# Four graph layers on eight cores: a new order for the first loads, the last edges and three masks

## The chip, the cores and the metric

The kernel runs on one Trainium2 chip, on all eight of its cores. Each core gets an eighth of the graphs and never talks to the others. The metric is the time of the slowest core in microseconds of device time. A profile of one execution shows every instruction of every core; unless a core is named, rows are of core 4, the slowest in that execution.

## The reference, cut to what matters

128 graphs of 64 nodes with 384 features pass through four graph layers. After each, `x = layernorm(x + layer(x, adj))`. The two layers that the change touches are the first and the last:

```python
# L0, two passes ("digcn")
u = einsum('bid,bjd->bij', h, h) / temper
a = softmax(u)
delta = a * adjacency_matrix
attn = delta / (sum(delta, -1) + 1e-10)
hl, hs, hr = h @ wl.T + b_l, h @ ws.T + b_s, h @ wr.T + b_r
ctx = (attn * upper) @ hl + diag(attn) * hs + (attn * lower) @ hr
h = relu(layernorm(ctx) * g + beta)
# L3, two passes ("relational")
u = u_left * (adj_tri + diag_mask) + u_right * adj_tri.T
delta_exp_u = exp(u) * adj
attention = delta_exp_u / (sum(delta_exp_u, 2) + 1e-10)
ctx = attention @ (h @ W_lin.T + b_lin)
h = relu(layer_norm(ctx) * ln_a + ln_b)
```

L1 and L2, between them, are attention layers with twelve heads. Everything is float32; a product of two float32 matrices is made as three products of split parts (high and low).

## The kernel before, in words

A core has 16 graphs. Two graphs (128 nodes) make one item, so a pass over the graphs has eight items. There are six passes: 0 and 1 (digcn), 2 and 3 (attention), 4 and 5 (relational). Items are numbered through the passes: item n is pair n % 8 of pass n // 8, so the digcn stage has items 0 to 15 and the relational stage 32 to 47. `LAST` is 47, `RUN` is 16.

Each engine has its own program, written out by hand as a list of steps (`over_steps`); in a step it works on several items at different depths. The order in which a program names its operations is the order of execution, and nothing reorders it. Engines meet in semaphores: `wait_ge` before an operation, `then_inc` behind it.

For one item of a graph stage the work runs so: TensorE turns x (`transpose_x`), ScalarE and VectorE copy it as high and low part (`take_hi`, `take_lo`), TensorE makes the products with the weights (`side`, `value`) and the logits (`own_product`, `product`). VectorE takes the logits (`take_logits`), ScalarE their exponentials, VectorE multiplies them with the edges (`mask`, L1171) and computes the denominator (`guard`, L1186). TensorE turns the masked matrix (`transpose_delta`, L586); in the digcn stage VectorE copies it with its sides masked (`take_sides`, L1303), in the relational stage ScalarE copies it. TensorE multiplies it with the values (`context`, L609 or L613). Then come the statistics of the result, its mean and variance (L1213, L1219), `centre`, `scale_and_offset` (L1240), `residual` (L1252), and the statistics of that sum; GpSimd works out the scales from them (`ctx_scale`, `z_scale`) and adds the biases to the values (`add_biases`, `add_bias`).

Three places matter here.

**The first loads.** All DMAs are issued by SyncE, one after the other, from one list (L468 to L488). Weights come as matrices of 576 KB; the first one is loaded in three parts, the next two, matrix 1 and matrix 2, whole. `load_edges(n)` (L446) must wait until item n - 2 has been masked, since there are two buffers of edges; for items 0 and 1 it waits for nothing. The items' x are loaded by `load_x`.

**Step 3 of the digcn stage on VectorE** (`begin`, L1312). Its program up to there is written out: the end of step 2 is the sum, statistics and centring of items 0 and 1. The first thing of step 4 is `take_sides(2)`. TensorE's next product, `context(2)`, needs that copy. In step 4 GpSimd's `k_rows` (three small operations on the biases of a later layer) stands once behind `add_biases(3)`.

**The end of the relational stage.** The edges of items 46 and 47 are each loaded by `relational` on SyncE, one step apart, with the store of a finished item's output between them. GpSimd makes the masks of the logits from them (`make_masks`), and behind that, in its order, the scale of item 45 (`ctx_scale`), `z_scale(44)`, `add_bias(46)`, `z_scale(45)`, `ctx_scale(46)`. On VectorE the last steps are written out in `end` (L1524).

Of the kernel before, what the change touches and what calls it, by code (L numbers as in the profile page):

```python
# [6 lines left out]
def four_graph_layers(nc, x, adj, adj_t, weights, vectors, qk_bias, beta, out):  # L7
# [47 lines left out]
    LAST = 3 * RUN - 1  # L55
# [8 lines left out]
    with ctx:  # L64
# [352 lines left out]
        def _(sp):  # L417
            def load_x(t):
                sp.dma_start(normed[:, t], x_t[t]).then_inc(x_loaded[t], 16)
# [50 lines left out]
                sp.dma_start(w_raw[:, 0, c], weights[0][:, c]).then_inc(first_in[c], 16)  # L470
            load_x(1)
            load_edges(0)
            load_edges(1)
            load_matrix(1)
            load_matrix(2)
            load_x(2)
            for h, half in enumerate(halves):
                sp.dma_start(vec[half, 0, 0:3], vectors[h, 0:3].partition_broadcast(N)).then_inc(first_vectors_in, 16)
# [23 lines left out]
                prefetch(1, s)  # L502

            def relational(s, item):
                if item(2) is not None:
                    load_edges(item(2))
                n = item(LAG[REL])
                if n is not None and n // PAIRS == ALL[-1]:
                    sp.wait_ge(*((last_ready, 1) if n == LAST else fin_ready.upto(n)))
                    sp.dma_start(out_t[n % PAIRS], normed[:, n % PAIRS]).then_inc(stored, 16)  # L510
                prefetch(2, s)
# [627 lines left out]
        def _(dve):  # L1139
# [136 lines left out]
            def digcn_steps():  # L1276
# [38 lines left out]
                def begin(s):  # L1315

                    if s == 0:
                        nc.vector.memset(y[:, 0], 0.0).then_inc(idle_rows_set, 1)
                        take_lo(0)
                        take_first_weights((0,), (0,))  # L1320
                        dve.wait_ge(constants, 1)
                        take_logits(0)
                        take_first_weights((0,), range(1, C))
                    elif s == 1:
                        mask(0)
                        delta_of(0)
                        take_sides(0)
                        take_lo(1)
                        take_logits(1)
                        mask(1)  # L1330
                        delta_of(1)
                        take_first_weights((1,), range(C))
                        take_sides(1)
                        take_first_weights((2,), range(C))
                        take_lo(2)
                        take_logits(2)
                        mask(2)
                    elif s == 2:
                        dve.wait_ge(first_vectors_in, 32)
                        keep_own(0)  # L1340
                        keep_own(1)
                        take_lo(3)
                        whole_context(0)
                        ctx_statistics(0)
                        ctx_aggregate(0)
                        dve.wait_ge(last_vectors_in, 32)
                        centre(0)
                        whole_context(1)
                        ctx_statistics(1)
                        ctx_aggregate(1)  # L1350
                        centre(1)
                    else:
                        scale_and_offset(0)
                        delta_of(2)

                def body(s, item):
# [2 lines left out]
                    n, whole_n, ended = item(1), item(2), item(3)  # L1359
                    norm = ended is not None and ended // PAIRS in NORMED  # L1360
                    if whole_n is not None:
                        take_sides(whole_n)
                        layer_begins(0, s - 2)
                        keep_own(whole_n)
                    if item(0) is not None:
# [124 lines left out]
            def relational_steps():  # L1490
# [34 lines left out]
                def end(s):  # L1525

                    if s == RUN + 1:
                        take_logits(LAST - 2)
                        mask(LAST - 2)
                        guard(LAST - 2)  # L1530
                        normalise(LAST - 3)
                        take_context(LAST - 2)
                    elif s == RUN + 2:
                        take_logits(LAST - 1)
                        take_logits(LAST)
                        scale_and_offset(LAST - 2)
                        mask(LAST - 1)
                        guard(LAST - 1)
                        mask(LAST)
                        guard(LAST)  # L1540
                        residual(LAST - 2)
                        keep_lin(LAST)
                        z_statistics(LAST - 2)
                        z_aggregate(LAST - 2)
                        ctx_statistics(LAST - 1)
                        ctx_aggregate(LAST - 1)
                        ctx_statistics(LAST)
                        ctx_aggregate(LAST)
                        centre(LAST - 1)
                        centre(LAST)  # L1550
                        scale_and_offset(LAST - 1)
                        residual(LAST - 1)
                        scale_and_offset(LAST)
                        z_statistics(LAST - 1)
                        residual(LAST)
                        z_aggregate(LAST - 1)
                        z_statistics(LAST)
                        z_aggregate(LAST)
                        finish_last(LAST)
# [332 lines left out]
```

## Time and profile before

| | |
|---|---|
| median of 3 runs | 380.02 us (378.92 to 381.45) |
| the profiled execution | 380.4 us; span of its slowest core (core 4) 378.7 us |
| spans of cores 0 to 7 | 378.6, 377.6, 376.2, 378.0, 378.7, 378.5, 378.0, 376.9 us |
| mean granted TensorE clock, cores 0 to 7 | 0.984, 0.992, 0.990, 0.992, 0.988, 0.984, 0.985, 0.989 |
| busy: TensorE, VectorE, ScalarE, GpSimd | 356.0 (94%), 267.7 (71%), 209.3 (55%), 206.6 (55%) us |
| chain that ended last, by engine | TensorE 85%, VectorE 5%, issue 3%, DMA 3%, GpSimd 2%, ScalarE 1%, SyncE 1% |

The span runs from a core's first to its last instruction. A busy share is an average over stages with different limits; the chain says who released whom, followed back from the last instruction. "Issue" is time in which an engine waited for nothing that the profile shows. PE is TensorE, DVE VectorE, ACT ScalarE, POOL GpSimd, SP or SPq SyncE.

### The profile page before, as it was taken

What the parts mean: (1) busy time and instruction counts of PE and PEld (TensorE: products, weight loads), DVE (VectorE), ACT (ScalarE), POOL (GpSimd) and SP (SyncE); (2) the same over time, 40 slices, a digit from 0 to 9 for tenths busy, and PEclk for the clock granted to TensorE, in tenths of its full rate; (3) what the DMA queues carried; (4) which work ended last, traced back from release to release, by engine and by line L of the source; (5) the groups of instructions that cost most, each with busy time, mean ns of one, the idle gap of its engine ahead of it and who ended that gap; (6) DMA issues with size and microseconds to landing.
All of it is one profiled execution on the core that took longest, in us unless ns stands there. A gap on an engine that the chain in (4) does not pass through costs nothing.

```text
span 378.7 us, 9348 instructions; the slowest of 8 cores (376.2 to 378.7 us)
## 1 busy us (share of the span) xinstructions
PE 356.0 (94%) x3206; PEld 317.7 (84%) x3206; DVE 267.7 (71%) x742; ACT 209.3 (55%) x462; POOL 206.6 (55%) x394
## 2 busy tenths in 40 slices
PE   6798999999999989999999999998899999999960
PEld 4687898988989989999999899997789898988850
DVE  3558788998997877888876787655465664667784
ACT  4655677666755463655566766656455545354430
POOL 7045636366775542444455676776373554556563
PEclk9999999999999999999999999999999999999995
DMA  7981425202303123113131311523131000011101
GB/s 178 225 260 18 97 68 117 83 7 48 69 5 72 25 49 89 28 37 94 28 81 26 85 28 37 124 76 80 30 92 35 10 11 12 9 36 51 37 21 64
DMA packets 21120, 24.05 MB, mean 64 GB/s; under 512 B 11344, under 2 KB 18000, under 8 KB 21072
## 3 DMA queue, kind: packets, MB, share of 16 engines
q1 hardware_dynamic: 21072, 23.44, 25.5%
q8 instruction: 26, 0.43, 0.5%
q14 instruction: 22, 0.18, 0.2%
HBM read 18.62 MB, written 1.57 MB: 53 GB/s over the span
## 4 chain that ended last, share of the span: by engine, by line
PE 85%; DVE 5%; issue 3%; DMA 3%; POOL 2%; ACT 1%; SPq 1%; POOLq 0%; DVEq 0%; ACTq 0%
PE bank L526 60%; PE bank L560 4%; PE bank L724 3%; PE bank L609 3%; PE bank L741 3%; PE bank L696 3%; PE bank L814 3%; DMA w_raw<-in_weights 2%; PE bank L613 2%; PE bank L625 1%; PE bank L586 1%; PE bank L757 1%; DMA edges<-in_adj 0%; DVE stats L1213 0%; POOL zln L1657 0%
## 5 line engine op out<-in xcount | busy, mean ns | idle before, releaser
L526 PE MATMUL bank<-w_hi,xt_hi 128*128 128x384 f32 x240 | 86.6, 361 | 2.5 <-DVE w_lo L1165 2.4
L526 PE MATMUL bank<-xt_hi,w_hi 128*128 128x256 f32 x288 | 83.1, 289 | 0.0
L526 PE MATMUL bank<-w_hi,xt_lo 128*128 128x384 f32 x240 | 80.7, 336 | 0.0
L526 PE MATMUL bank<-w_lo,xt_hi 128*128 128x384 f32 x240 | 80.6, 336 | 0.0
L526 PE MATMUL bank<-xt_lo,w_hi 128*128 128x256 f32 x288 | 79.9, 277 | 0.0
L526 PE MATMUL bank<-xt_hi,w_lo 128*128 128x256 f32 x288 | 79.8, 277 | 0.0
L526 PEld LDWEIGHTS bank<-xt_hi,w_hi 128*128 128x128 f32 x288 | 54.2, 188 | 3.3 <-issue 3.1
L1699 POOL TENSOR_TENSOR attn_work<-attn_work,vec 128x384 f32<-128x384 f32 x32 | 33.1, 1055 | 42.7 <-ACT attn_work L952 42.7
L526 PEld LDWEIGHTS bank<-xt_lo,w_hi 128*128 128x128 f32 x288 | 54.1, 188 | 0.0
L526 PEld LDWEIGHTS bank<-xt_hi,w_lo 128*128 128x128 f32 x288 | 54.1, 188 | 0.0
L1150 DVE TENSOR_TENSOR xt_lo<-bank,xt_hi 128x384 fp32r<-128x384 f32 x48 | 26.5, 553 | 35.5 <-ACT whole_inputs L889 23.7
L526 PEld LDWEIGHTS bank<-w_hi,xt_hi 128*128 128x128 f32 x240 | 45.3, 189 | 6.3 <-DVE w_lo L1165 2.8
L526 PEld LDWEIGHTS bank<-w_lo,xt_hi 128*128 128x128 f32 x240 | 45.3, 189 | 0.0
L526 PEld LDWEIGHTS bank<-w_hi,xt_lo 128*128 128x128 f32 x240 | 45.1, 188 | 0.0
L1752 POOL TENSOR_TENSOR attn_work<-attn_work,top 128x384 f32<-128x384 f32 x32 | 26.6, 830 | 20.2 <-DVE top L1419 18.1
L952 ACT ACTIVATE attn_work<-bank 64x384 f32<-64x384 f32 x64 | 31.1, 486 | 10.9 <-PE bank L526 8.8
L1009 ACT ACTIVATE attn_work<-attn_work 128x384 f32<-128x384 f32 x32 | 16.8, 525 | 30.5 <-POOL attn_work L1752 30.5
L884 ACT ACTIVATE xt_hi<-bank 128x384 fp32r<-128x384 f32 x48 | 23.6, 494 | 17.2 <-PE bank L560 14.8
L1654 POOL TENSOR_SCALAR zln<-zmv 128x1 f32<-128x1 f32 x32 | 7.6, 239 | 46.6 <-DVE zmv L1268 45.5
L1786 POOL TENSOR_TENSOR graph_work<-graph_work,vec 128x384 f32<-128x384 f32 x15 | 15.1, 1006 | 30.0 <-ACT graph_work L1088 30.0
L924 ACT ACTIVATE normed<-z,zln 128x384 f32<-128x384 f32 x31 | 22.0, 711 | 11.2 <-POOL zln L1660 11.1
L1158 DVE TENSOR_TENSOR w_lo<-w_raw,w_hi 128x384 fp32r<-128x384 f32 x48 | 27.5, 595 | 0.0
(140 smaller groups left out, 761.7 us busy)
## 6 DMA issues: line engine op xcount, KB each, us to landing
w_raw<-in_weights SPq DMA_DIRECT2D x18, 576.0 KB, 4.9
v_in<-v_kept_tile SPq DMA_DIRECT2D x64, 49.5 KB, 2.0
vec<-in_vectors SPq DMA_DIRECT2D x6, 288.0 KB, 4.8
normed<-in_x SPq DMA_DIRECT2D x8, 192.0 KB, 8.6
edges<-in_adj SPq DMA_DIRECT2D x48, 32.0 KB, 1.8
out<-normed SPq DMA_DIRECT2D x8, 192.0 KB, 2.0
vec<-in_vectors SPq DMA_DIRECT2D x2, 480.0 KB, 6.3
vec<-in_vectors SPq DMA_DIRECT2D x4, 192.0 KB, 6.7
```

The source lines that it names most:

```text
L526: last = nc.tensor.matmul(outp, l(c), r(c), start=(c == 0 and k == 0), stop=(c == C - 1 and k == 2))
L560: last = nc.tensor.transpose(turned(n)[:, c * P:(c + 1) * P], source(n)[:, c * P:(c + 1) * P], ident[:, :])
L609: last = nc.tensor.matmul(bank[halves[g], ctx_bank(n), 0:D], delta2[:, b, halves[g]], values[:, b, g * D:(g + 1) * D], start=True, stop=True)
L884: nc.scalar.activation(xt_hi[:, n % 4].rearrange("p c i -> p (c i)"), turned(n), ACT.Copy).then_inc(xt_hi_ready.sem, 1)
L924: nc.scalar.activation(target(n), z_of(n), ACT.Identity, bias=zln[:, n % 2, 2:3], scale=zln[:, n % 2, 1:2]).then_inc(fin_ready.sem, 1)
L952: last = nc.scalar.activation(values[to, n % 2, g * D:(g + 1) * D], bank[halves[g], side_bank(n, m), 0:D], ACT.Copy)
L1009: nc.scalar.activation(probs[:, 2 * first:2 * end], shifted[:, 2 * first:2 * end], ACT.Exp, scale=SCALE[n // PAIRS]).then_inc(probs_ready[ ...
L1150: nc.vector.tensor_tensor(xt_lo[:, n % 4].rearrange("p c i -> p (c i)"), turned(n), xt_hi[:, n % 4].rearrange("p c i -> p (c i)").bitcast( ...
L1158: nc.vector.tensor_tensor(w_lo[:, w, c], w_raw[:, m % RAW, c], w_hi[:, w, c].bitcast(fp32), ALU.subtract).then_inc(weights_lo, 1)
L1699: nc.gpsimd.tensor_tensor(both, both, vec[:, n // PAIRS % 2, g], ALU.add).then_inc(sides_kept[g].sem, 1)
L1752: nc.gpsimd.tensor_tensor(shifted[:, slots], scores[:, slots], top[:, n % 2, slots].unsqueeze(2).broadcast_to([P, count, N]), ALU.subtract ...
L1786: nc.gpsimd.tensor_tensor(lin_values[:, n % 2], lin_values[:, n % 2], vec[:, n // PAIRS % 2, 0], ALU.add).then_inc(lin_kept.sem, 1)
```

## The change

Four edits, all of order; no operation is added or dropped, and no buffer changes.

1. In the list of first loads, matrix 1 goes ahead of the edges of item 1, and after matrix 2 SyncE waits until matrix 1 has landed before it issues the load of item 2's x and everything behind it.
2. The edges of item 47 are loaded right behind those of item 46, and so before the store of item 43.
3. `take_sides(2)` moves from the head of step 4 to the head of step 3, ahead of `scale_and_offset(0)` and `delta_of(2)`.
4. In the last VectorE step the masks and guards of items 46 and 47 stand right behind their logits, ahead of `scale_and_offset(45)`, and `keep_lin(47)` stands behind the statistics of item 45.

```diff
@@ first loads, SyncE
             load_x(1)
             load_edges(0)
+            load_matrix(1)
             load_edges(1)
-            load_matrix(1)
             load_matrix(2)
+            sp.wait_ge(weights_in[1], 16)
             load_x(2)
@@ relational, SyncE
-                if item(2) is not None:
+                if item(2) is not None and item(2) != LAST:
                     load_edges(item(2))
+                if item(2) == LAST - 1:
+                    load_edges(LAST)
@@ digcn, VectorE, begin: step 3
                     else:
+                        take_sides(2)
                         scale_and_offset(0)
                         delta_of(2)
@@ digcn, VectorE, body
                     if whole_n is not None:
-                        take_sides(whole_n)
+                        if whole_n > 2:
+                            take_sides(whole_n)
@@ relational, VectorE, end
                         take_logits(LAST)
-                        scale_and_offset(LAST - 2)
                         mask(LAST - 1)
                         guard(LAST - 1)
                         mask(LAST)
                         guard(LAST)
+                        scale_and_offset(LAST - 2)
                         residual(LAST - 2)
-                        keep_lin(LAST)
                         z_statistics(LAST - 2)
                         z_aggregate(LAST - 2)
+                        keep_lin(LAST)
```

How the first loads stand on SyncE, before (-) and now (+); `normed<-in_x` is a load of x, the `vec` loads are the vectors of the first pass:

```order
 L470 DMA w_raw<-in_weights 128x384 x3
 L419 DMA normed<-in_x 128x384
-L452 DMA edges<-in_adj 128x64 x2
-L425 DMA w_raw<-in_weights 128x1152 x2
-L419 DMA normed<-in_x 128x384
-L478 DMA vec<-in_vectors 64x1152 x2
+L452 DMA edges<-in_adj 128x64
+L425 DMA w_raw<-in_weights 128x1152
+L452 DMA edges<-in_adj 128x64
+L425 DMA w_raw<-in_weights 128x1152
+L419 DMA normed<-in_x 128x384 [waits weights_in1]
+L479 DMA vec<-in_vectors 64x1152 x2
```

Matrix 1 is issued one DMA sooner, item 1's edges one later, and the wait stands ahead of item 2's x.

On VectorE in step 3 of the digcn stage, before (L1308 is the copy of `take_sides(2)`, L1248 `scale_and_offset(0)`, L1204 the sum of item 2's context):

```order
L1224 SCALAR_TENSOR_TENSOR y<-bank,mv,vec 128x384 [waits ctx_mean]
L1248 SCALAR_TENSOR_TENSOR y_b<-y,ln,vec 128x384 [waits ln_scale,centred]
L1192 SCALAR_TENSOR_TENSOR denom<-expsum,dsum 128x1 [waits ln_scale,delta_ready]
L1299 ISA graph_work,diagonal<-graph_work,diagonals 128x64 [waits ctx_summed,delta_ready]
L1299 ISA diagonal 128x1
L1308 TENSOR_TENSOR graph_work<-bank,sides 128x128 [waits ctx_ready,delta_t_ready]
```

and now, the same lines three numbers further on:

```order
L1227 SCALAR_TENSOR_TENSOR y<-bank,mv,vec 128x384 [waits ctx_mean]
L1311 TENSOR_TENSOR graph_work<-bank,sides 128x128 [waits ctx_ready,delta_t_ready]
L1251 SCALAR_TENSOR_TENSOR y_b<-y,ln,vec 128x384 [waits ln_scale,centred]
L1195 SCALAR_TENSOR_TENSOR denom<-expsum,dsum 128x1 [waits ln_scale,delta_ready]
L1302 ISA graph_work,diagonal<-graph_work,diagonals 128x64 [waits ctx_summed,delta_ready]
L1302 ISA diagonal 128x1
```

The copy has passed four operations.

On VectorE at the end of the relational stage, behind the logits of item 47, now (the two pairs of masks are of items 46 and 47, `y_b` and `z` of item 45, `graph_work<-bank,vec` is `keep_lin(47)`); before, the row `y_b` stood ahead of the masks and `keep_lin(47)` right behind the row `z`:

```order
L1183 TENSOR_TENSOR graph_work<-graph_work,edges 128x64 [waits delta_t_ready,edges_loaded0,exp_ready]
L1184 ISA graph_work,dsum<-graph_work,edges 128x64
L1184 ISA dsum 128x1
L1199 TENSOR_SCALAR denom<-dsum 128x1 [waits ln_scale,delta_ready]
L1183 TENSOR_TENSOR graph_work<-graph_work,edges 128x64 [waits delta_t_ready,edges_loaded1,exp_ready]
L1184 ISA graph_work,dsum<-graph_work,edges 128x64
L1184 ISA dsum 128x1
L1199 TENSOR_SCALAR denom<-dsum 128x1 [waits ln_scale,delta_ready]
L1251 SCALAR_TENSOR_TENSOR y_b<-y,ln,vec 128x384 [waits ln_scale,centred]
L1260 SCALAR_TENSOR_TENSOR z<-y_b,normed 128x384 [waits fin_ready,offset]
L1265 BN_STATS zstats<-z 128x6 [waits z_ready]
L1521 TENSOR_TENSOR graph_work<-bank,vec 128x384 [waits ctx_ready,value_ready0]
```

Both masks have passed `scale_and_offset(45)`, and both statistics of item 45 have passed `keep_lin(47)`.

## Rows read from the trace of the kernel before

**Rows 1.** TensorE's waits: line, whom it waited for, us in total, times, longest.

```profile
PE bank L586 <- DVE dsum L1181: 2.2, 2, 1.1
PE bank L609 <- DVE graph_work L1308: 1.1, 1, 1.1
```

**Rows 2.** The chain that ended last, first 40 us: start, us, what.

```profile
4.08 9.39 DMA w_raw<-in_weights
```

**Rows 3.** Two DMA issues, item 2's x and item 0's: KB each, us to landing.

```profile
normed<-in_x SPq DMA_DIRECT2D x1, 192.0 KB, 12.0
normed<-in_x SPq DMA_DIRECT2D x1, 192.0 KB, 2.8
```

**Rows 4.** Timeline, start: start, us, engine, operation, in brackets idle time before, releaser.

```profile
12.35 0.23 DVE L1180 TENSOR_TENSOR graph_work<-graph_work,edges 128x64 f32<-128x64 f32 x1 [0.51 <-ACT graph_work L938]
...
14.66 0.45 PE L526 MATMUL bank<-w_hi,xt_hi 128*128 128x384 f32 x1 [1.24 <-DVE w_lo L1165]
...
18.02 0.49 PE L560 MATMUL bank<-ident,normed 128*128 128x128 f32 x3
```

**Rows 5.** Busy time by stretch, core 0: stretch, busy by engine, PEclk, DMA, GB/s.

```profile
12.00:13.00 1.00, 1.00 (x3) 1.00 (x4) 0.49 (x4) 0.73 (x3) 0.00 (x0) 0.50 0.88 183
```

**Rows 6.** Timeline of VectorE and TensorE around step 3 of the digcn stage.

```profile
31.31 0.61 DVE L1248 SCALAR_TENSOR_TENSOR y_b<-y,ln,vec 128x384 f32<-128x384 f32 x1
...
32.05 0.29 DVE L1308 TENSOR_TENSOR graph_work<-bank,sides 128x128 f32<-128x128 f32 x1
...
32.39 0.87 PE L609 MATMUL bank<-attn_work,graph_work 128*64 128x384 f32 x4 [1.08 <-DVE graph_work L1308]
...
32.72 0.55 DVE L1150 TENSOR_TENSOR xt_lo<-bank,xt_hi 128x384 fp32r<-128x384 f32 x1
...
33.40 0.62 DVE L1204 SCALAR_TENSOR_TENSOR bank<-attn_work,diagonal,bank 128x384 f32<-128x384 f32 x1
```

**Rows 7.** Timeline, GpSimd, VectorE and TensorE, two steps on (items 3, 2 and 4).

```profile
36.52 2.00 POOL L1699 TENSOR_TENSOR attn_work<-attn_work,vec 128x384 f32<-128x384 f32 x2 [3.92 <-ACT attn_work L952]
...
41.11 0.62 DVE L1248 SCALAR_TENSOR_TENSOR y_b<-y,ln,vec 128x384 f32<-128x384 f32 x1 [0.62 <-POOL ln L1679]
...
43.38 0.33 PE L586 MATMUL bank<-ident,graph_work 128*128 128x128 f32 x1
```

**Rows 8.** SyncE's waits, as rows 1: its longest in total.

```profile
SPq L452 <- DVE dsum L1181: 148.2, 29, 11.5
```

**Rows 9.** Timeline of SyncE: the issue of item 47's edges.

```profile
357.01 0.33 SPq L452 DMA_DIRECT2D edges<-in_adj  x1
```

**Rows 10.** Timeline of ScalarE and VectorE in the last step.

```profile
362.02 0.26 ACT L941 ACTIVATE graph_work<-graph_work 128x64 f32<-128x64 f32 x1 [0.59 <-DVE graph_work L1504]
...
362.95 0.62 DVE L1248 SCALAR_TENSOR_TENSOR y_b<-y,ln,vec 128x384 f32<-128x384 f32 x1 [0.97 <-POOL ln L1691]
363.49 0.22 DVE L1180 TENSOR_TENSOR graph_work<-graph_work,edges 128x64 f32<-128x64 f32 x1
...
364.49 1.33 DVE L1257 SCALAR_TENSOR_TENSOR z<-y_b,normed 128x384 f32<-128x384 f32 x1
365.84 0.56 DVE L1516 TENSOR_TENSOR graph_work<-bank,vec 128x384 f32<-128x384 f32 x1
...
367.00 0.53 DVE L1213 BATCH_NORM_STATS2 stats<-bank 128x6 f32<-128x384 f32 x1
...
370.03 0.62 DVE L1248 SCALAR_TENSOR_TENSOR y_b<-y,ln,vec 128x384 f32<-128x384 f32 x1 [0.59 <-POOL ln L1691]
```

**Rows 11.** Timeline of GpSimd in the last step: `add_bias(46)`, `z_scale(45)`, `ctx_scale(46)`.

```profile
364.37 1.03 POOL L1786 TENSOR_TENSOR graph_work<-graph_work,vec 128x384 f32<-128x384 f32 x1
367.17 0.21 POOL L1654 TENSOR_SCALAR zln<-zmv 128x1 f32<-128x1 f32 x1 [1.78 <-DVE zmv L1268]
...
368.36 0.55 POOL L1683 TENSOR_TENSOR ln<-mv,plus_half 128x1 f32<-128x1 f32 x1
```

**Rows 12.** The same `add_bias(46)` on core 7.

```profile
362.89 1.37 POOL L1786 TENSOR_TENSOR graph_work<-graph_work,vec 128x384 f32<-128x384 f32 x1 [0.15 <-ACT graph_work L1088]
```

## The prediction

> **What bounds the kernel.** I read the page first (busy shares, chain of waits): TensorE is busy nearly throughout and is most of the chain, so a microsecond counts only where TensorE waits, or at the two ends, where it has nothing to do. The waits of TensorE come next. Besides its first matrices it waits once for the copy of item 2's masked matrix, 1.1 us, and twice for a masked matrix before it is turned, 1.1 us each; the second of these is item 46's, at the end [rows 1]. Then the DMAs: matrix 1 is under way for 9.39 us and stands in the chain of core 4 [rows 2], and item 2's x, issued 1 us later, for 12.0 us, where the program's first load of that size took 2.8 [rows 3]: the later loads share the engines with matrix 1. Last come the timelines of the start, of step 3 and of the end, and the same of the other cores, since the time is the slowest core's. The reader is to see in them for each edit which wait ends last, and what would end last without it.
>
> **Edit 1, the first loads.** On core 4 TensorE stands for 1.24 us until matrix 1 is split [rows 4]. Matrix 1 now goes out one DMA (about half a microsecond) sooner, and item 2's x and two loads of 288 KB no longer run beside it. At worst it lands that half microsecond sooner, at best early enough that nothing is left of the 1.24. I take 1 us for core 4. But cores 0 and 5 have spans of 378.6 and 378.5, and there is no such wait on them: their TensorE works from 12 to 13 us without a gap at a granted clock of 0.50, which is the level of 1.2 GHz [rows 5], after waits for the first matrix. Edit 1 doesn't touch that, since no load is taken away from beside the first matrix but those that come last. **For the slowest core edit 1 is worth 0.1 us**, from 378.7 to 378.6.
>
> What it delays: SyncE now stands until matrix 1 has landed, some 12 to 13 us, and all that is behind (x of items 2 to 7, the vectors, edges 2 and 3, the next weights) goes out 5 to 7 us later. Item 2's x is needed at 18.02 [rows 4]. Issued at 12.5 behind what is left of matrix 2, it takes between 2.8 and 12.0 us [rows 3]; I take 3 to 4, since the row of 2.8 is that of an empty queue and matrix 2 alone is in this one. It lands at about 16, hidden by the products with matrices 1 and 2. The vectors have until 20 us or more, the later x longer. Cost 0, range 0 to 6.
>
> Item 1's edges are now behind 576 KB. Their masking begins at 12.35 [rows 4], and 0.7 us of VectorE work and then the split of matrix 1 stand behind it. If matrix 1 lands at 12, nothing is lost; if at 13.0, VectorE begins 0.7 us late and core 4 gets back only some 0.2 of its 1.24. The other cores had matrix 1 by 10.7 to 12.9. The Trainium skill, "DMA: Bandwidth & Descriptors", section "Queues, rings and completion order", says that each DMA engine takes the descriptors of one issuer's ring in order. By that the edges cannot land before matrix 1's share on any engine is read, which speaks against this edit; the trace can't show it yet, as the edges were ahead.
>
> **Edit 3, item 2's copy in step 3.** It ran at 32.05, with four operations ahead of it that began at 31.31; TensorE's product began at 32.39 after 1.08 us of waiting [rows 6]. Now it runs at 31.31, as its input is long there, and the product begins 0.74 sooner. What is late next? VectorE has no idle time here, and its work stays the same; it gains only at the sum of item 2, which began at 33.40 because the product ended at 33.26, and would have been free 0.47 after 32.72, at 33.2 [rows 6]: 0.2 us. With it come the logits and exponentials of item 3, then ScalarE's copy of its values, which also waited 0.24 for TensorE, and then GpSimd: it begins the biases of item 3 at 36.52, is busy without a gap through them, `k_rows` and the scale of item 2, and releases VectorE at 41.11, whose mask of item 4 lets TensorE turn it at 43.38 [rows 7]. TensorE comes there with no slack: it already waits some 0.15. So its 0.74 shrinks to what GpSimd's chain gains, 0.2 + 0.24. **I take 0.45; bounds 0.2 and 0.74.** From there every engine is shifted alike, and it stays, as TensorE's other waits are for work that itself waits for TensorE.
>
> **Edit 2, the last edges.** The load of item 47's edges waits for the mask of item 45, like all loads of edges [rows 8], and goes out at 357.01 [rows 9], 0.1 us behind that mask; the store of item 43 had been out for 2 us. Loading 47 earlier in the list doesn't free its buffer: **worth 0**. The store passes behind two loads, to some 358; its wait had ended, and the stores behind it come at 365 and later. It could cost something only if its 192 KB came ahead of the edges on the engines, up to the 2 us that a store takes; it is issued after them, so 0.
>
> **Edit 4, the last masks.** VectorE idles 0.97 us before `scale_and_offset(45)` at 362.95, as GpSimd makes that scale only behind item 47's masks. The exponentials of item 47 are done at 362.28. The two masks with guards take 1.0 us together (363.49 to 364.49) [rows 10]. Now the first fits into the idle time and the second ends at about 362.9. The wait of TensorE for item 46 (1.1 us, [rows 1]) goes, as its product before is done by 362.8; the next product, of item 47, ends at 364.7 in place of 365.8. `scale_and_offset(45)` begins at 363.1, 0.15 later. Its residual z begins at 363.75. It was 1.33 us long at 364.49 [rows 10], while GpSimd had `add_bias(46)` at 364.37 for 1.03 [rows 11]; elsewhere it is 0.56. Now it is done at 364.3, before that addition. Then the statistics of item 45 and `keep_lin(47)`, 1.16 together (365.84 to 367.00), end at 365.5. Both contexts are free at 365.5: item 46's waits for GpSimd's addition, at 365.4. GpSimd no longer idles 1.78 for item 45's mean [rows 11]: `z_scale(45)` begins at 365.4 and takes 1.2 (367.17 to 368.36). Context 46 takes 0.85, from 365.45 to 366.3, its statistics 0.7, to 367.0, and from there the scale takes 1.67 (368.36 to 370.03), to 368.8 with the handing over. That operation was at 370.03 [rows 10], and all behind it is as before. **I take 1.15.** Cores 2, 6 and 7, where the edges came sooner, would gain 0.5, but they aren't the slowest; lower bound 0.35, from the first rival.
>
> **Sum** against the profiled execution (span 378.7, time 380.4): 0.1 + 0.45 + 0 + 1.15 = 1.7, so a span of 377.0 and a time of 378.7. The median of the runs, 380.02, is 0.4 below that execution: **378.3 us**.
>
> **The rivals.** (a) *The port is lost to GpSimd after all.* z(45) comes at 364.4 rather than 363.75, since masks slow GpSimd's small operations (and so the scale it waits for), and then stands through `add_bias(46)`. All of the end shifts by 0.8 and edit 4 is worth 0.35: 379.1. For it: it was so on core 4 (1.33). Against it: on core 7 z began first, and the addition stretched to 1.37 instead of 1.03 [rows 12]; the margin is 0.6 us. The Trainium skill, "SBUF — State Buffer", section "SBUF: two separate sides", has this as a lock: of a VectorE operation with two inputs in SBUF and a GpSimd operation that reads it, whichever starts first blocks the other for its whole length. The rows of both cores agree. Chance 0.2.
>
> (b) *The start is worth more.* Fewer loads beside the first matrix's last part end the waits after which cores 0 and 5 had the half clock; then all start like cores 1 and 7, which are 0.5 to 1 us ahead at step 3: 377.4. Against it: those loads go out after the first matrix's last part. Chance 0.15.
>
> (c) *Slower: item 2's x is late.* It stands at the gate, and the one price that the trace has for it in company is 12.0 us [rows 3]. It decides from 18.02 on, 5.5 us after its issue; at 12.0 TensorE would stand 6 us and the time be 378.3 + 6 = 384. With 7 us, 379.8. Chance 0.05, as only matrix 2 is ahead.
>
> (d) *The change does nothing at its places*, because GpSimd's chain gives back all of edit 3, and the edges of item 47 happen to land later than now: 379.7. Chance 0.1.
>
> **The numbers.** My forecast has 0.5. It is the likeliest at 378.3; its own range, with bounds of the terms (sum 0.7 to 2.9) and medians that scatter (the three runs lie 2.5 us apart), is 377.0 to 379.4. The range takes in (a), (b) and most of (d): 376.7 to 379.9. 1% is 3.8 us, about what a measurement of this kernel can tell: faster by that means below 376.2, which needs (b) with all upper bounds, 0.06; slower means above 383.8, which only (c) gives, 0.03; within 1%, 0.91.
>
> **What would show it.** Item 2's context without a wait before it, and at item 4's turn a TensorE wait of some 0.3 us. On VectorE in the last step no idle time between item 47's logits and the masks beyond the exponentials, a z(45) of 0.56 us, TensorE without a wait at item 46, 8.7 us from `scale_and_offset(46)` to the end as before. Item 47's edges still 0.1 us behind the mask of 45. Item 2's x landed before TensorE asks. Wrong would be: a gap before item 2's turn, a z(45) over 1 us, or a slowest core whose lead at step 3 is gone by item 5.

## The result, and the profile after

The changed kernel takes **378.53 us** (median of 14 of 16 runs, 377.6 at the lowest) against 380.0 us of the kernel before (15 of 16 runs, 378.92 at the lowest). The ratio is **0.9962, 95% interval 0.9946 to 0.9977**: a gain of 0.9 to 2.1 us. The profiled execution took 378.53 us; its slowest core (core 6) has a span of 376.8 us, where core 4 of the kernel before had 378.7. Here and below, medians, ratios and mean spans leave out the few executions in which the cores of a die ran at a lower clock and the time was some 5% longer or more.

From the page of the changed kernel, the chain that ended last by engine, then TensorE's waits on core 6 (line, whom it waited for, us in total, times, longest). They answer to the busy shares of the table above and to [rows 1]:

```profile
PE 82%; DVE 6%; issue 4%; POOL 3%; DMA 2%; ACT 2%; SPq 0%; POOLq 0%; DVEq 0%; ACTq 0%
```

```profile
PE bank L589 <- DVE dsum L1184: 1.2, 2, 1.1
PE bank L616 <- POOL graph_work L1791: 1.2, 1, 1.2
...
PE bank L612 <- DVE graph_work L1311: 0.3, 1, 0.3
```

Of the two waits of 1.1 us for a masked matrix one is gone, item 46's; the 1.2 is the other one together with item 4's of 0.18. The wait for item 2's copy is 0.3 in place of 1.1. New is the second row: the context of item 46 waits 1.2 us for GpSimd's `add_bias(46)`.

**The start.** SyncE on core 6 (start, us, operation), matrix 1 the first row. Then the landing time of item 2's x, and that of item 1's edges (KB, us to landing):

```profile
3.60 0.43 SPq L425 DMA_DIRECT2D w_raw<-in_weights  x1
4.08 0.43 SPq L452 DMA_DIRECT2D edges<-in_adj  x1
4.55 0.47 SPq L425 DMA_DIRECT2D w_raw<-in_weights  x1
10.77 0.33 SPq L419 DMA_DIRECT2D normed<-in_x  x1
```

```profile
normed<-in_x SPq DMA_DIRECT2D x1, 192.0 KB, 2.8
```

```profile
edges<-in_adj SPq DMA_DIRECT2D x1, 32.0 KB, 6.9
```

The x goes out at 10.77 and lands at 13.6; TensorE turns it at 17.26. It takes 2.8 us, not the 12.0 of [rows 3]. Matrix 1 lands at 10.8, and item 1's edges behind it at 11.0. No core waits more than 0.17 us for matrix 1 (core 4 before: 1.24, [rows 4]), and none shows the half clock of [rows 5]. The first looks like edit 1's doing; whether the second is too, the experiments have to tell.

**Step 3**, core 6: VectorE's copy, `scale_and_offset(0)` behind it, TensorE's context of item 2, and 11.29 us later its turn of item 4. This answers to [rows 6, 7].

```profile
30.55 0.28 DVE L1311 TENSOR_TENSOR graph_work<-bank,sides 128x128 f32<-128x128 f32 x1
30.74 0.61 DVE L1251 SCALAR_TENSOR_TENSOR y_b<-y,ln,vec 128x384 f32<-128x384 f32 x1
30.88 0.87 PE L612 MATMUL bank<-attn_work,graph_work 128*64 128x384 f32 x4 [0.34 <-DVE graph_work L1311]
...
42.17 0.33 PE L589 MATMUL bank<-ident,graph_work 128*128 128x128 f32 x1 [0.18 <-DVE dsum L1184]
```

The wait before the context is 0.34 on every one of the eight cores (before: 1.08, 0.74 more). From the context to item 4's turn it is 11.28 to 11.31 us on the eight cores; before it was 10.99 (32.39 to 43.38), without a wait before the turn. 0.3 of the 0.74 is given back there.

**The end**, core 6, in order of time, the rows between them left out; the operations are those of [rows 10, 11]. The first row is GpSimd's first mask from item 47's edges, the row of 0.84 us a part of `z_scale(44)`, the rows of 1.00 and 1.53 us are `add_bias(46)` and the context of item 46.

```profile
359.57 0.32 POOL L1800 TENSOR_TENSOR graph_work<-edges,triangle 128x64 f32<-128x64 f32 x1 [2.89 <-issue]
362.10 0.62 DVE L1251 SCALAR_TENSOR_TENSOR y_b<-y,ln,vec 128x384 f32<-128x384 f32 x1
362.29 0.84 POOL L1662 TENSOR_TENSOR zln<-zln,minus_half 128x1 f32<-128x1 f32 x1
362.75 0.56 DVE L1260 SCALAR_TENSOR_TENSOR z<-y_b,normed 128x384 f32<-128x384 f32 x1
363.45 1.00 POOL L1791 TENSOR_TENSOR graph_work<-graph_work,vec 128x384 f32<-128x384 f32 x1
364.60 1.53 PE L616 MATMUL bank<-graph_work 128*128 128x384 f32 x4 [1.21 <-POOL graph_work L1791]
365.52 0.57 DVE L1216 BATCH_NORM_STATS2 stats<-bank 128x6 f32<-128x384 f32 x1 [0.94 <-PE bank L616]
366.45 0.55 POOL L1688 TENSOR_TENSOR ln<-mv,plus_half 128x1 f32<-128x1 f32 x1 [0.67 <-DVE mv L1222]
368.11 0.62 DVE L1251 SCALAR_TENSOR_TENSOR y_b<-y,ln,vec 128x384 f32<-128x384 f32 x1
```

z(45) is 0.56 long and stands ahead of the addition, and VectorE doesn't idle before `scale_and_offset(45)`. Now VectorE waits for TensorE (0.94), TensorE for GpSimd (1.21). From 368.11 to the end it is 8.7 us, as before.

**A ruler for the end.** Two distances describe a core, whatever the kernel did earlier: from `scale_and_offset(44)` to GpSimd's first mask of item 47 (how late its edges are; call it E), and from `scale_and_offset(44)` to `scale_and_offset(46)`. On core 4 before they are 3.54 and 12.94 (357.09, 360.63, 370.03), on core 6 after 3.70 and 12.24. E is the landing of the second of item 47's two loads (its edges turned) plus 0.12 us, on every core of every kernel here. Over the eight cores of each kernel two lines come out. Before: 11.8 while E is under 2.4, else E + 9.4. After: 11.2 while E is under 2.7, else E + 8.54 (to 8.6). **Edit 4 is worth 0.6 us on a core with early edges and 0.88 on one with late edges.** Edit 2 doesn't decide whether edges are late: E is over 2.6 on 25 of 56 cores in the seven profiled executions with it, and on 30 of 56 in the seven without.

### The profile page after: what moved, and what is told of

Same layout as the page of the kernel before. It is cut to its first block, busy times and chain, and to the rows that moved or that the text cites. A ratio compares the mean times of both kernels' runs of the same rounds, so it can differ in the third digit from the quotient of the medians.

```text
span 376.8 us, 9348 instructions; the slowest of 8 cores (374.7 to 376.8 us)
## 1 busy us (share of the span) xinstructions
PE 357.0 (95%) x3206; PEld 318.6 (85%) x3206; DVE 267.8 (71%) x742; ACT 208.8 (55%) x462; POOL 206.7 (55%) x394
## 4 chain that ended last, share of the span: by engine, by line
PE 82%; DVE 6%; issue 4%; POOL 3%; DMA 2%; ACT 2%; SPq 0%; POOLq 0%; DVEq 0%; ACTq 0%
PE bank L529 58%; PE bank L563 4%; PE bank L727 3%; PE bank L744 3%; PE bank L612 3%; PE bank L699 3%; PE bank L817 3%; PE bank L616 2%; DMA w_raw<-in_weights 2%; PE bank L628 1%; PE bank L589 1%; PE bank L760 1%; DVE stats L1216 1%; POOL attn_work L1704 1%; POOL zln L1662 1%
```

## The experiments

Each kernel was timed beside the kernel before. Besides the ratio to it I give the mean span of all cores over all executions, which scatters less than the slowest core's time. For the kernel before it was 377.52, 377.46 and 377.40 us in the three sessions. By the scatter of the executions, the last column is good to about 0.2 us either way (0.5 for c1), an estimate.

| kernel | time | ratio to before (95%) | mean span | less than before |
|---|---|---|---|---|
| e1, edit 1 alone | 380.94 | 1.0001 (0.9986 to 1.0017) | 377.61 | -0.09 |
| e2, edit 2 alone | 380.11 | 0.9997 (0.9980 to 1.0013) | 377.39 | 0.13 |
| e3, edit 3 alone | 379.95 | 0.9978 (0.9965 to 0.9990) | 377.09 | 0.43 |
| e4, edit 4 alone | 379.67 | 0.9982 (0.9967 to 0.9998) | 376.80 | 0.72 |
| w1, the whole change | 379.27 | 0.9970 (0.9951 to 0.9988) | 376.12 | 1.34 |
| n1, without the gate | 379.50 | 0.9972 (0.9956 to 0.9989) | 376.23 | 1.23 |
| k1, whole + k_rows early | 378.52 | 0.9945 (0.9923 to 0.9968) | 375.56 | 1.90 |
| b1, whole + add_bias first | 380.45 | 1.0002 (0.9986 to 1.0019) | 377.60 | -0.14 |
| k2, k1 + b1 + ScalarE moved | 379.49 | 0.9975 (0.9958 to 0.9992) | 376.04 | 1.36 |
| m1, masks of edit 4 alone | 379.90 | 0.9983 (0.9966 to 0.9999) | 376.89 | 0.51 |
| m2, keep_lin of edit 4 alone | 379.98 | 0.9991 (0.9979 to 1.0003) | 377.11 | 0.29 |
| c1, k1 without edits 1, 2 | 378.62 | 0.9953 (0.9936 to 0.9970) | 375.71 | 1.69 |

The medians of the kernel before in the three sessions (e1 to e4; w1 to b1; k2 to c1) were 380.73, 380.31 and 380.27.

### Each edit alone

```diff
 # e1: edit 1 only, on the kernel before
-            load_edges(1)
             load_matrix(1)
+            load_edges(1)
             load_matrix(2)
+            sp.wait_ge(weights_in[1], 16)
```

> The kernel before with edit 1 alone (matrix 1 a DMA sooner, SyncE waits for it before item 2's x). My forecast had 0.1 us for the slowest core, as its half clock of TensorE at 12 to 13 us stays: time 379.9, some cores at a granted clock of 0.50 there. Rival (b), the start is worth more: no core shows the half clock, the slowest core is ahead by 0.5 to 1 us at step 3, time 379.0 to 379.5. A third reading: the half clock comes and goes by chance from run to run; then one or two cores show it here too. Item 2's x lands at 14 to 17 us and TensorE does not wait for it.

It gained nothing that can be measured, and rival (b) falls with it. One core (core 4) shows the half clock though its loads go out in edit 1's order. Busy time by stretch (stretch; busy by engine; PEclk, DMA share, GB/s):

```profile
13.00:14.00 1.00, 1.00 (x4) 1.00 (x4) 0.51 (x5) 1.00 (x4) 0.00 (x0) 0.50 0.48 180
14.00:15.00 1.00, 1.00 (x5) 1.00 (x4) 1.00 (x5) 0.66 (x2) 0.00 (x0) 0.50 1.12 177
```

That core had waited 0.52, 0.64 and 0.75 us for parts of the first matrix, and it is the slowest of its kernel (378.6). Over all fourteen profiled executions the half clock between 8 and 17 us is on 8 of 56 cores without edit 1 and on 7 of 56 with it (b1 alone has three). Over all executions, a mean granted clock under 0.9865 (in the profiles of these two kernels the cores with the half clock at the start, and no other) is on 14 of 96 cores of e1 and on 37 of 272 of the kernel before. So it comes from execution to execution, and edit 1 doesn't change the chance by anything that shows. That the first profile after had none was luck.

What edit 1 does remove is the wait for matrix 1: over 0.25 us on 10 of those 56 cores without it (the longest 1.74), on none of the 56 with it. What it adds: item 1's edges are sometimes late, in e1 on core 1, where TensorE's turn waits for their mask:

```profile
10.96 0.33 PE L587 MATMUL bank<-ident,graph_work 128*128 128x128 f32 x1 [0.82 <-DVE dsum L1182]
```

The same on one core of w1 (0.28) and one of k1 (0.52); without edit 1 there is one such wait, of 0.23 us (core 0 of m2).

```diff
 # e2: edit 2 only, on the kernel before
-                if item(2) is not None:
+                if item(2) is not None and item(2) != LAST:
                     load_edges(item(2))
+                if item(2) == LAST - 1:
+                    load_edges(LAST)
```

> The kernel before with edit 2 alone (edges of item 47 loaded ahead of the store of item 43). Forecast: 0, as the load waits for the mask of item 45 and goes out about 0.1 us behind it; time 380.0, scale_and_offset(46) at the same distance from scale_and_offset(44) on each core as before (11.8 to 13.3 us). Rival: the load gains what lies between it and the store, up to 0.5 us, and the late cores' distance falls from about 12.9 to 12.4; time 379.5.

No gain (the 0.13 is within the scatter of the means), the distances from `scale_and_offset(44)` to `scale_and_offset(46)` are 11.8 to 13.1 as before, and late edges are as frequent (E of 3.29 to 3.69 on three cores).

```diff
 # e3: edit 3 only, on the kernel before
                     else:
+                        take_sides(2)
                         scale_and_offset(0)
...
-                        take_sides(whole_n)
+                        if whole_n > 2:
+                            take_sides(whole_n)
```

> The kernel before with edit 3 alone (item 2's copy first in step 3). Forecast: TensorE's wait before context(2) falls from 1.08 to about 0.34, its wait at item 4's turn grows to about 0.3, and the distance from context(2) to that turn grows from 10.99 to about 11.3, so that 0.45 us remain: time 379.55. Rivals: the whole 0.74 stays (distance 10.99, time 379.3), or all but 0.2 goes (distance 11.5, 379.8).

The mean span is 0.43 us shorter. The wait before the context is 0.34 on all cores, and item 4's turn comes 11.30 to 11.31 behind it on six cores. On cores 1 and 3 it is 11.58, with a wait of 0.44 to 0.45 there, and core 6 of the kernel before had such an extra too (11.27); what makes it isn't known. So the forecast's 0.45 holds, and neither 0.74 nor 0.2. This kernel also shows what the old order of loads can do. On core 7 item 2's x was issued with matrices 1 and 2 ahead of it and no gate; the DMA row is for the issues of its moment, the other is TensorE's:

```profile
normed<-in_x SPq DMA_DIRECT2D x1, 192.0 KB, 12.8
```

```profile
17.79 0.44 PE L560 MATMUL bank<-ident,normed 128*128 128x128 f32 x2 [1.05 <-DMA normed<-in_x]
```

```diff
 # e4: edit 4 only, on the kernel before
                         take_logits(LAST)
-                        scale_and_offset(LAST - 2)
                         mask(LAST - 1)
...
                         guard(LAST)
+                        scale_and_offset(LAST - 2)
                         residual(LAST - 2)
-                        keep_lin(LAST)
                         z_statistics(LAST - 2)
                         z_aggregate(LAST - 2)
+                        keep_lin(LAST)
```

> The kernel before with edit 4 alone (masks of 46 and 47 behind their logits, keep_lin(47) behind the statistics of item 45). Forecast 1.15 us: time 378.85, z(45) 0.56 us long, no TensorE wait at item 46. By what the profile of the whole change shows, cores where the edges of item 47 come late gain 0.7 to 1.3 (distance between scale_and_offset of 44 and of 46 down from 12.9 to 11.2 to 12.2) and the early ones 0.6 (11.8 to 11.2): time 379.0 to 379.4, with TensorE waiting about 1.2 us for GpSimd's add_bias(46). Rival (a): z(45) stands through add_bias(46), 1.3 us long, and 0.35 is gained: 379.65.

0.72 us of mean span, and on every core the distances of the changed kernel: 11.21 early, 12.21 at an E of 3.68. z(45) is 0.56 on all eight, so rival (a) falls. On core 7 (E 3.69) GpSimd's addition, then TensorE's wait for it:

```profile
363.85 0.99 POOL L1786 TENSOR_TENSOR graph_work<-graph_work,vec 128x384 f32<-128x384 f32 x1
```

```profile
364.99 1.53 PE L613 MATMUL bank<-graph_work 128*128 128x384 f32 x4 [1.20 <-POOL graph_work L1786]
```

### The whole again, and without the gate

> The whole change again, beside the kernel before on the same chip as the edits alone. If the four edits add up (alone, by the mean span of all cores: +0.1, -0.1, -0.4, -0.7 us), it is 1.2 us faster than before, ratio 0.997, and the share of cores with a mean granted clock under 0.9865 is as in the kernel before (37 of 272). Rival: edit 1 pays only together with the others, or the half clock of the start is rarer; then 1.8 to 2.2 us faster, ratio 0.9945, and nearly no core under 0.9865.

1.34 us of mean span, where the four edits alone sum to 1.19: they add up, within the scatter. One core (core 2) has the half clock from 12 to 15 us, with edit 1 in place, and over all executions 7 of 88 cores are under 0.9865. The first timing of this same kernel had 1 of 112, and a mean span of 375.76 against 376.12 here: some of its good time was luck or belongs to that session.

```diff
 # n1: the whole change, without the wait
             load_matrix(2)
-            sp.wait_ge(weights_in[1], 16)
             load_x(2)
```

> The whole change without SyncE's wait for matrix 1. If the wait does nothing for the end, the time is that of the whole change within 0.3 us, though TensorE waits 0.2 to 1 us for matrix 1 on some cores. Rival: the wait is what holds matrix 1 together, and without it the kernel is 0.5 to 1 us slower than the whole change. Second rival: the wait makes item 2's x late in some executions; then it is faster without it.

The time is that of w1. No core waits over 0.17 for matrix 1, so on these eight cores its earlier issue suffices and the gate isn't needed for that. On core 1 the x took 12.1 us and TensorE waited for it:

```profile
17.13 0.55 PE L562 MATMUL bank<-ident,normed 128*128 128x128 f32 x3 [0.22 <-DMA normed<-in_x]
```

Together with core 7 of e3 this turns my rival (c) round. Item 2's x takes 8.9 to 14.0 us on the 64 cores without the gate, and TensorE waits for it on two of them. On the 48 with the gate it goes out 5 to 7 us later, takes 2.3 to 5.2 us and lands at least 1.4 us before TensorE turns it.

### What takes back part of edit 3

```diff
 # k1: the whole change, GpSimd's k_rows moved
                         z_scale(item(4))
+                    if s == 4:
+                        k_rows()
                     layer_begins(0, s - 1)
                     if item(1) is not None:
                         add_biases(item(1))
-                    if s == 4:
-                        k_rows()
```

> The whole change, with GpSimd's k_rows ahead of add_biases(3) in step 4, in the 3.55 us in which it idles there. If k_rows on GpSimd is what took back part of edit 3: the distance from context(2) to item 4's turn falls from 11.3 to 10.99, TensorE has no wait (over 0.15 us) there, and the time is 0.3 us below the whole change. Rival: VectorE's own chain gave it back (free only at 33.2); then the distance stays at 11.2 to 11.3 and the time is the same.

The turn comes 10.99 to 11.01 us behind the context in place of 11.3, without a wait, and the ratio is the best of all. GpSimd on core 6 of the changed kernel, the biases of item 3, `k_rows` behind them and only then the scale of item 2:

```profile
35.32 2.00 POOL L1704 TENSOR_TENSOR attn_work<-attn_work,vec 128x384 f32<-128x384 f32 x2 [3.55 <-ACT attn_work L955]
37.31 0.31 POOL L1644 TENSOR_SCALAR k_bias_rows<-bias_col,pair_rows 128x3 f32<-128x3 f32 x1
...
38.58 0.27 POOL L1678 TENSOR_SCALAR ln<-denom 128x1 f32<-128x1 f32 x1
```

And on core 6 of k1: `k_rows`, the biases of item 3, and at once the scale of item 2; then TensorE's turn of item 4.

```profile
31.33 0.32 POOL L1644 TENSOR_SCALAR k_bias_rows<-bias_col,pair_rows 128x3 f32<-128x3 f32 x1
31.75 0.30 POOL L1645 TENSOR_SCALAR k_bias_rows<-bias_col,pair_rows 128x3 f32<-128x3 f32 x1
32.13 0.22 POOL L1647 TENSOR_SCALAR beta_scaled<-beta_col 128x1 f32<-128x1 f32 x1
34.91 2.00 POOL L1704 TENSOR_TENSOR attn_work<-attn_work,vec 128x384 f32<-128x384 f32 x2 [2.56 <-ACT attn_work L955]
36.91 0.26 POOL L1678 TENSOR_SCALAR ln<-denom 128x1 f32<-128x1 f32 x1
```

```profile
41.44 0.27 PE L589 MATMUL bank<-ident,graph_work 128*128 128x128 f32 x1
```

The gain is larger than the 0.3 expected: from the context of item 2 to `scale_and_offset(44)` it is 324.44 us on core 3 (30.15 to 354.59), 325.00 in the changed kernel (core 1: 30.18 to 355.18). 0.3 of the 0.56 comes at item 4's turn, the rest at the next context, 13.1 us behind that of item 2 in place of 13.6. The kernel before had 324.70 (core 4, 32.39 to 357.09): 0.26 of the 0.56 was lost there already, and edit 3 added the 0.3. So GpSimd's 1.27 us of three tiny operations (0.31, 0.30 and 0.37 us long on core 6 after, with the gaps between them) held TensorE at two places; the rival, VectorE's chain, falls.

### The new wait for add_bias(46)

```diff
 # b1: the whole change, GpSimd's end reordered
                         ctx_scale(LAST - 2)
-                        z_scale(LAST - 3)
+                        add_bias(LAST - 1)
                     elif s == RUN + 2:
-                        add_bias(LAST - 1)
+                        z_scale(LAST - 3)
                         z_scale(LAST - 2)
```

> The whole change, with GpSimd's add_bias(46) ahead of z_scale(44) and not behind it. It is then done at about 363.2 and not at 364.45 on the slowest core; TensorE's wait of 0.6 to 1.2 us before context(46) goes. But it now begins before z(45), which must then stand for it: z ends 0.4 late. Expected: scale_and_offset(46) 0 to 0.4 us earlier, time 0.2 below the whole change. Rival: VectorE's delay passes straight to the statistics of item 46, and the time is 0.3 us above.

Both expectations missed: it lost 1.5 us of mean span, and `scale_and_offset(46)` is 12.8 us behind that of 44 on seven cores (13.2 on the eighth), where early cores of the changed kernel have 11.2. The context of item 46 waits 0.2 us at most, but that of item 47 stands. Core 0, ScalarE's output of item 44, its copy of item 47's turned matrix behind it, and TensorE:

```profile
364.15 0.71 ACT L927 ACTIVATE normed<-z,zln 128x384 f32<-128x384 f32 x1 [2.31 <-POOL zln L1665]
...
364.88 0.45 ACT L1083 ACTIVATE graph_work<-bank 64x64 f32<-64x64 f32 x2
...
365.38 0.91 PE L616 MATMUL bank<-graph_work 128*128 128x384 f32 x2 [1.55 <-ACT graph_work L1083]
```

ScalarE's program has the operation that waits for `z_scale(44)`, now later, ahead of the one that TensorE needs.

```diff
 # k2: k1 with b1's order on GpSimd, and on ScalarE
                         take_delta_t(LAST - 1)
-                        finish(LAST - 3)
                         take_delta_t(LAST)
+                        finish(LAST - 3)
                         finish(LAST - 2)
```

> The kernel of k1_krows_early, with add_bias(46) ahead of z_scale(44) as in b1_bias_first, and on ScalarE the output of item 44 (which waits for z_scale(44)) behind the copy of item 47's turned matrix. If b1 was slow only because ScalarE stood in order behind z_scale(44): context(47) follows at once, scale_and_offset(46) is 11.2 us behind that of 44 on cores with early edges as in k1, and with late edges 7.9 behind the masks of item 47 instead of 8.54; time 0 to 0.4 us below k1. Rival: z(45) standing through add_bias(46) and the later z_scale(44) cost VectorE and GpSimd as much as context(46) gains; then the distance stays at 8.5 or more and the time is that of k1 or above.

ScalarE's block is gone, the loss is not: 11.80 between the two scales on the six cores with early edges (k1: 11.22), 12.01 at an E of 3.46, against 12.00 by the line E + 8.54, and 11.93 at 3.12, against 11.66. Core 3: the statistics of item 46 are combined at 365.05, but GpSimd begins its scale only at 365.97, behind two `z_scale`:

```profile
365.05 0.18 DVE L1222 BATCH_NORM_AGGREGATE mv<-stats 128x2 f32<-128x6 f32 x1
...
365.76 0.26 POOL L1665 TENSOR_SCALAR zln<-zmv,zln 128x1 f32<-128x1 f32 x1
...
365.97 0.55 POOL L1688 TENSOR_TENSOR ln<-mv,plus_half 128x1 f32<-128x1 f32 x1
```

The rival was right: what the addition gains, the later `z_scale(44)` takes, as it now fills GpSimd's idle 0.67 us before that scale, and more. z(45) stands for the addition only on the core with the latest edges (core 5, 1.26 us).

### The two halves of edit 4

m1 is the first two places of the diff of e4 (the masks), m2 the last two (`keep_lin`).

> The kernel before with the first half of edit 4 alone: masks and guards of 46 and 47 ahead of scale_and_offset(45); keep_lin(47) stays right behind z(45). If the gain is that z(45) and the masks no longer wait (as forecast), this half has all of it: scale_and_offset(46) 11.2 us behind that of 44 on early cores, 8.54 behind item 47's masks on late ones (before: 11.8 and 9.42), time 0.7 us below before. Rival: GpSimd's scale of item 45 is then late by keep_lin's 0.55, and the distances are 11.8 and 9.1; 0 to 0.3 us.

> The kernel before with the second half of edit 4 alone: keep_lin(47) behind the statistics of item 45. If GpSimd's scale of item 45 is what item 46's scale waits behind, this gives up to 0.5 us (11.3 and 8.9 us instead of 11.8 and 9.42). By my forecast's reading, in which z(45) and the masks are the gain, it gives 0.

Neither reading was right alone. With late edges the masks bring it all: 12.05 at an E of 3.49 (E + 8.56), and keep_lin alone only 0.18 (12.49 at 3.26, E + 9.23). With early edges it is the other way: m1 11.62 to 11.64 (0.18 gained), m2 11.36 (0.44 gained), both 11.21. The distances tell this; the times of m1 and m2 alone would not. Early, m1's GpSimd idles for item 45's mean, with item 46's scale behind it (core 3):

```profile
364.58 0.21 POOL L1654 TENSOR_SCALAR zln<-zmv 128x1 f32<-128x1 f32 x1 [1.23 <-DVE zmv L1268]
```

### Without edits 1 and 2

c1 is the kernel before with edits 3 and 4 and k1's `k_rows`.

> The kernel before with edits 3 and 4 and with k_rows ahead of add_biases(3), and without edits 1 and 2. If these two are worth nothing, it has the time of k1_krows_early, 1.9 us below the kernel before, and the same share of cores with the half clock at the start. Rival: edit 1's order is worth something beside the others; then it is 0.3 to 0.8 us above k1.

It has k1's time within 0.1 us; by the last column it is 0.2 us short of k1, less than its scatter, and its interval takes in k1's ratio. One core (core 3) has the half clock, and core 4 waited 1.69 us for matrix 1 and is the slowest (376.9); no core with edit 1 has such a wait. It was timed in 6 executions only, so edits 1 and 2 together could still be worth some tenths of a us.

## Why the prediction was right, and where its steps missed

- **Sum.** Forecast 1.7 us and 378.3; measured 378.53, a gain of 0.9 to 2.1 us, and in w1 0.5 to 1.9. By mean spans 1.34. The likeliest case was the one that came; the sum was some 0.3 too large, most of it in edit 4. That the first time lies only 0.2 us from the forecast is in part luck: w1's ratio of 0.9970 on the forecast's 380.02 gives 378.9.
- **Edit 1, 0.1.** Right as far as the runs can tell (e1 is 0.09 the other way, within its scatter), and for the reason given: in 38 of 93 executions of the kernel before the slowest core had a mean granted clock under 0.9865, where the cores with the half clock at the start lie (0.984 and 0.985 in its profile), and edit 1 doesn't reach that. "Core 4 gets 1 us" holds as mechanism: no core with the new order waits over 0.25 us for matrix 1. Three details missed. Core 6 of the kernel before had the half clock too, not only cores 0 and 5. Matrix 1 landed at 10.8 on core 6, not at 12 to 13, so x went out at 10.77 and landed at 13.6, not 16. And "if late" for item 1's edges did happen, on 3 of 56 cores, for 0.28 to 0.82 us. On core 6 they landed at 11.0 (4.08 + 6.9), just behind matrix 1 (3.60 + 7.2 = 10.8), and on all 56 cores with this order they landed behind it, by 0.16 to 1.7 us. The Trainium skill, "DMA: Bandwidth & Descriptors", section "Queues, rings and completion order", has each DMA engine take the descriptors of one issuer's ring in order; these times agree with it, though no run isolates it.
- **Edit 3, 0.45.** Right to 0.02 (0.74 less 0.31), and its cap by GpSimd's chain was shown by k1. The list of what would show it had the context of item 2 without a wait; 0.34 is left, as 1.08 less the working's own 0.74 says. The forecast wait of 0.3 at item 4's turn was 0.18: the working had TensorE waiting some 0.15 there already, but [rows 7] have no wait at 43.38, and part of the delay comes at the context before that turn (6.6 us behind item 2's in place of 6.47). The step missed that the same chain also holds the context behind the turn.
- **Edit 2, 0.** Right.
- **Edit 4, 1.15.** Mechanism right, size off: 0.88 at core 4's lateness, 0.6 on early cores. Counted from GpSimd's first mask of item 47, the context of item 46 was to begin at +4.8 and its GpSimd scale at +6.4; on core 6 they are at +5.03 and +6.88. The addition begins 3.88 behind that mask and not 3.74 as on core 4 before, since an operation of `z_scale(44)` on the way to it takes 0.84 us and not 0.73; TensorE begins 0.15 behind its end; and the statistics with their aggregation take 0.93 to the next engine and not 0.7. Half of this was covered, as the 1.15 had some 0.2 us to spare. The working also put the whole gain into z(45), the masks and the wait; m1 and m2 show that so it is with late edges, but that on early cores most of the gain is `keep_lin(47)` no longer standing ahead of item 45's statistics. "0.5 on the early cores" was 0.6. TensorE's wait went from item 46's turn to its context (1.21 us). The working had such a wait, from 364.7 to 365.45, but the list of what would show it said "TensorE without a wait at item 46".
- **Rivals.** (a) and (b) were refuted, by e4 and by e1. (c) had the sign wrong: behind the gate item 2's x takes 2.3 to 5.2 us, and where it was late there was no gate. (d) didn't come.
- **The port.** z(45) ran first on every core of the changed kernel and was 0.56 long. On cores with early edges the addition starts 0.21 behind it and takes 1.22 us, against 1.00 where they don't meet. On core 6 of b1, where the addition began first, z(45) took 1.39. So whichever is second takes longer, though a little less than if it stood for all of the first: what the addition does behind the end of z(45) is 0.88 us and not 1.00, and z(45) on core 6 of b1 ends 0.41 behind the addition and not 0.56. The lock that the Trainium skill, "SBUF — State Buffer", section "SBUF: two separate sides", states fits both in who stands for whom, and in the times to within 0.15 us.

## What to carry to other kernels

A wait at the start that one profiled core shows is worth only what the slowest core loses by it over many executions; look at all cores, and at more than one profile, before crediting a load order. Small operations on a side engine (here 1.3 us of tiny GpSimd work for a later layer) belong in its idle time ahead of a large operation, not behind it: moving it was worth 0.56 us, about as much as edit 3, whose gain it had cut. When an operation is moved on one engine, follow its consumer's place in the order of every other engine: b1's loss was in ScalarE's queue, k2's in GpSimd's own.

## What the runs showed of the hardware that was not expected

- The same load of 192 KB took 2.3 to 5.2 us on 48 cores when it was held back until matrix 1 had landed, and 8.9 to 14.0 us on 64 cores when it was issued right behind the two matrices; held back, it landed sooner (12.8 to 16.1 against 14.2 to 19.0).
- TensorE's half clock (0.50, which is 1.2 GHz) at the start falls on 15 of the 112 cores profiled, for 3 to 7 us, each time after waits for parts of the first matrix. The waits alone don't decide it: core 4 of w1 waited 0.58 and 1.61 us and kept the full clock, core 2 waited 0.58 and 1.21 and fell. What does decide it stays open.
- Whether item 47's edges come early or 0.5 to 2 us late differs from core to core of one execution (E from 2.1 to 4.25 us). The second of the two loads goes out 0.29 to 0.30 us behind `scale_and_offset(44)` on all 112 cores and takes 1.67 to 3.83 us. The cause stays open too; it is worth up to 1.6 us of a core's end.
- The last store of a core takes 2.1 to 2.4 us on 97 cores and 3.0 to 3.1 us on 15, all with even numbers, and lengthens their spans by some 0.8 us. Core 2 of e4, the slowest there, is one, and so is core 2 of w1. The cause stays open.
